# A vision tower of one layer: attention steps on two banks, and a new order of copies, masks and statistics

**Profile.** The page is one execution under the profiler, slowest core; times in us unless marked ns, Lnnn a source line. Parts: engine busy times, 40 slices in busy tenths (PEclk is TensorE's granted clock), DMA queues, the critical chain, the costliest instruction groups (busy, mean ns, idle before and its releaser), DMA issues.

```text
span 222.0 us, 5645 instructions
## 1 busy us (share of the span) xinstructions
PE 204.4 (92%) x2227; PEld 187.1 (84%) x2227; DVE 159.7 (72%) x450; ACT 103.7 (47%) x235; POOL 33.7 (15%) x42
## 2 busy tenths in 40 slices
PE   7999699979789799999999999999999898889994
PEld 3776699967688799899989998999899788779894
DVE  3003449899899896989698969796988798576634
ACT  1202024404426940793079317931794576366470
POOL 9000219720012001200120002000201000101000
PEclk9999799999999999999999999999999999999999
DMA  6997725263341351430130022012201121010011
GB/s 165 356 361 258 233 55 227 55 151 54 34 148 42 33 177 46 46 128 35 40 36 2 35 52 27 1 38 49 25 0 38 35 28 15 0 38 0 0 40 53
DMA packets 35802, 17.52 MB, mean 79 GB/s; under 512 B 28096, under 2 KB 33088, under 8 KB 35776
## 3 DMA queue, kind: packets, MB, share of 16 engines
q1 hardware_dynamic: 34464, 14.77, 25.9%
q10 hardware_dynamic: 1312, 2.39, 3.5%
HBM read 13.88 MB, written 3.27 MB: 77 GB/s over the span
## 4 chain that ended last, share of the span: by engine, by line
PE 62%; DVE 19%; ACT 6%; SPq 4%; issue 4%; DMA 4%; POOL 1%; DVEq 0%; ACTq 0%
PE d L274 38%; PE v L274 7%; PE s_ps L274 5%; PE a_ps L274 4%; DMA wqkv_raw<-wqkv 4%; DVE kbd_a L880 3%; PE a_ps L374 3%; SPq L213 2%; DVE wt_s L868 2%; DVE kbd_b L883 2%; SPq L214 2%; ACT pT L646 1%; PE v L305 1%; DVE st L826 1%; DVE ssum L858 1%
## 5 line engine op out<-in xcount | busy, mean ns | idle before, releaser
L1092 POOL TENSOR_TENSOR rstd<-ve,mhalf 128x2 f32<-128x2 f32 (+1 forms) x18 | 12.6, 700 | 170.4 <-DVE ve L830 170.3
L274 PE MATMUL d<-wf,x_s 128*128 128x192 f32 x156 | 29.7, 344 | 2.4 <-DVE wf L912 2.4
L274 PE MATMUL d<-xT,win_s 128*128 128x256 f32 x230 | 30.1, 286 | 1.5 <-DVE wt_s L955 0.8
L274 PEld LDWEIGHTS d<-xT,win_s 128*128 128x128 f32 x230 | 28.1, 188 | 2.8 <-issue 1.0
L274 PEld LDWEIGHTS d<-wf,x_s 128*128 128x128 f32 x156 | 26.7, 200 | 3.4 <-DVE wf L912 2.9
L642 ACT ACTIVATE pexp<-ssub 128x408 f32<-128x408 f32 x16 | 8.7, 544 | 37.4 <-DVE ssub L852 37.4
L947 DVE TENSOR_TENSOR gl_lo<-pinv_s,gl_hi 128x512 fp32r<-128x512 f32 (+1 forms) x26 | 17.5, 678 | 12.1 <-ACT gl_hi L703 12.1
L699 ACT ACTIVATE pinv_s<-d,bin_s 128x256 f32<-128x256 f32 x46 | 19.1, 466 | 6.1 <-PE d L274 5.6
L274 PE MATMUL d<-w_s,gl_hi 128*128 128x384 f32 x90 | 21.0, 350 | 0.0
L880 DVE TENSOR_SCALAR kbd_a<-kT,mask_s 128x272 f32<-128x272 f32 x64 | 18.6, 364 | 0.0
L274 PE MATMUL d<-xT,wqkv_s 128*128 128x256 f32 (+1 forms) x115 | 17.6, 293 | 0.0
(11 more groups left out here) (129 smaller groups left out, 403.4 us busy)
## 6 DMA issues: line engine op xcount, KB each, us to landing
x_s<-xt SPq DMA_DIRECT2D x6, 768.0 KB, 6.6
wt_s<-wt SPq DMA_DIRECT2D x8, 288.0 KB, 4.8
x_s<-xt ACTq DMA_DIRECT2D x2, 768.0 KB, 6.1
v_dram<-wt_s SPq DMA_DIRECT2D x8, 192.0 KB, 2.0
vbd<-v_dram SPq DMA_DIRECT2D x96, 16.0 KB, 2.0
out_p<-wt_s SPq DMA_DIRECT2D x8, 192.0 KB, 1.9
pinv_s<-pinvt SPq DMA_DIRECT2D x8, 128.0 KB, 5.7
wqkv_raw<-w ACTq DMA_DIRECT2D x1, 576.0 KB, 3.7
```

Source lines behind the costliest of these rows:

```text
L274: return pe.matmul(out, lhsT, rhs, start=start, stop=stop)
L1092: pool.tensor_tensor(rstd[:, ln, at:at + n], ve[:, ln, at:at + n], mhalf[:, 0:n], ALU.pow).then_inc(pool_rstd, 1)
```

**Starting point.**

- median of three runs: 221.85 us (221.33 to 223.24)
- the profiled execution: 223.78 us
- its span in the profile: 222.0 us
- TensorE matmul busy (PE): 204.4 us, 92%
- VectorE busy (DVE): 159.7 us, 72%
- ScalarE busy (ACT): 103.7 us, 47%
- GpSimd busy (POOL): 33.7 us, 15%
- chain that ended last, by engine: PE 62%, DVE 19%, ACT 6%, SPq 4%, issue 4%, DMA 4%

**Task.**

```python
w = einsum('po,eco->ecp', pinv, proj_weight)           # fold: 1024 -> 256 pixels
h = einsum('bcipjq,ecpq->bije', patches, w) + bias     # 128 x 16 x 192
h = concat([cls, h])                                   # 128 x 17 x 192
q, k, v = layernorm(h) @ w_qkv + b_qkv                 # 12 heads of 16
h = h + softmax(q @ k.T / sqrt(16)) @ v @ w_out + b_out
out = h + gelu(layernorm(h) @ w_in + b_in) @ w_ffn_out # 192 -> 768 -> 192
```

**Modification.**

- Attention steps with an odd number now all use bank `v_ps[0]`, the others `a_ps`; the waits before the transposes of the probabilities, and before the values that use `v_ps[0]`, follow from that.
- TensorE: the transposes of the probabilities of `s1` come ahead of the second turn and of the projections; the turn of the next group comes behind the first half of the second feed-forward product.
- ScalarE: the probabilities of `s1` are copied ahead of the context of `s0`, the turned activations and q and k; from turn 2 on the exponential comes ahead of the copy of the next group's turned activations.
- VectorE: the folded weights are copied first, ahead of the class statistics and the split of the qkv weights; in the loop the masks and the context of `s1` come ahead of the next group's statistics, and its normalisation comes between the first and the second low half of the hidden layer; the next group's low half comes behind the softmax sum.

```diff
--- before.py
+++ after.py
@@ -144,7 +144,7 @@
 
         def attn_bank(s):
 
-            return v_ps[0] if s == 1 else a_ps
+            return v_ps[0] if s % STEPS == 1 else a_ps
 
         def turn_bank(p):
             return v_ps[1] if p >= 2 else d_ps[0]
@@ -345,7 +345,9 @@
                 if s == 1:
                     pe.wait_ge(dve_h, TILES * 3 + 1)
                 if s >= 2:
-                    pe.wait_ge(act_ct, s)
+                    pe.wait_ge(act_ct, s - 1)
+                if s % STEPS == 1 and v_early(s // STEPS + 1):
+                    pe.wait_ge(dve_val, s // STEPS + 2)
                 for tl in range(2):
                     for hf in range(2):
                         last = pe.transpose(attn_bank(s)[0:HK, (tl * 2 + hf) * P:(tl * 2 + hf + 1) * P],
@@ -423,7 +425,7 @@
                 pe.wait_ge(act_x1, p + 1)
                 pe.wait_ge(dve_lo, p + 1)
                 if f == 2 and v_early(p):
-                    pe.wait_ge(act_ct, 2)
+                    pe.wait_ge(act_ct, STEPS * (p - 1))
                     pe.wait_ge(dve_val, p)
                 if f < 2 and p == 0:
                     pe.wait_ge(dve_h, 2 * TILES)
@@ -478,7 +480,7 @@
             for t in range(TILES):
                 embed_group(0, t)
             pe.wait_ge(dve_cls_xn, 1)
-            pe.wait_ge(small_in, 16 * 3)
+            pe.wait_ge(small_in, 16 * 7)
             turn(d_ps[3], xn1, 0, 0).then_inc(pe_cls_t, 1)
             embed_group(1, 0)
             pe.wait_ge(dve_cls_lo, 1)
@@ -513,10 +515,10 @@
                 if i == 1:
                     c_transposes(0)
                     c_transposes(1)
+                if i >= 2:
+                    second_ffn(i - 2, 0)
                 if prj:
                     turn_group(p)
-                if i >= 2:
-                    second_ffn(i - 2, 0)
                 if 2 <= i < G - 1:
                     second_ffn(i - 2, 1)
                 if d == 0:
@@ -544,20 +546,17 @@
                     project_group(p, 2)
                 elif i == G - 1:
                     second_ffn(i - 2, 1)
+                p_transposes(s1)
                 if emb and i >= 2:
                     turn_second(d)
                 c_transposes(s0)
-                if not emb:
+                if i == 1:
+                    project_group(p, 2)
+                if not emb or i == 1:
                     turn_second(d)
                 if emb and i >= 2:
                     project_group(p, 1)
-                if i == 1:
-                    project_group(p, 2)
-                    turn_second(d)
-                if i == G - 2:
-                    project_group(p, 0)
-                p_transposes(s1)
-                if emb:
+                if prj:
                     project_group(p, 0)
                 if i == G - 1:
                     pe.wait_ge(act_ct, s0 + 1)
@@ -767,23 +766,23 @@
                     c_out(s0)
                     c_out(s1)
                     continue
-                if prj:
+                if i == 1:
                     high_1(p)
                 exp(s0)
+                if prj and i >= 2:
+                    high_1(p)
                 p_out(s0)
                 if i in (1, G - 2):
                     qk_out(p, 1)
                 exp(s1)
+                p_out(s1)
                 if not emb or i == 1:
                     c_out(s0)
                 high_2(d)
                 if emb and i >= 2:
                     c_out(s0)
                     qk_out(p, 1)
-                if i == G - 2:
-                    qk_out(p, 0)
-                p_out(s1)
-                if emb:
+                if prj:
                     qk_out(p, 0)
                 if d == 0:
                     act.wait_ge(late_in, 16 * 3)
@@ -900,17 +899,17 @@
                 for m in range(2):
                     ins = dve.memset(qT[:, r, m, QT:QW], 0.0)
             ins.then_inc(dve_init, 1)
+            for n in range(4):
+                dve.wait_ge(pe_fold, n + 1)
+                dve.tensor_copy(wf[:, n // 2].rearrange("p c e -> p (c e)")[:, (n % 2) * 288:(n % 2 + 1) * 288],
+                                fold_ps[n][:, 0:288]).then_inc(dve_fold, 1)
+            dve.wait_ge(spread_in[0], 16 * 2)
+            stats(lambda t: hcls, 0, 1)
             dve.wait_ge(act_w, 1)
             for to, at, n in QKV_COLS:
                 ins = dve.tensor_tensor(wqkv_s[:, 2:4, to:to + n], wqkv_raw[:, :, at:at + n],
                                         wqkv_s[:, 0:2, to:to + n].bitcast(F32), ALU.subtract)
             ins.then_inc(dve_w, 1)
-            dve.wait_ge(spread_in[0], 16 * 2)
-            stats(lambda t: hcls, 0, 1)
-            for n in range(4):
-                dve.wait_ge(pe_fold, n + 1)
-                dve.tensor_copy(wf[:, n // 2].rearrange("p c e -> p (c e)")[:, (n % 2) * 288:(n % 2 + 1) * 288],
-                                fold_ps[n][:, 0:288]).then_inc(dve_fold, 1)
             normalise(lambda t: hcls, xn1, 0, 1, ("cls", 0)).then_inc(dve_cls_xn, 1)
 
             def embedded(a, t):
@@ -998,12 +997,14 @@
                     context(s1, summed)
                     continue
                 softmax_top(s0)
-                if prj:
+                if i == 1:
                     low_1(p)
                 if i >= 2:
                     finished(i - 2, 0)
                 if i >= 2:
                     summed = softmax_sum(s0)
+                if prj and i >= 2:
+                    low_1(p)
                 if 2 <= i < G - 1:
                     finished(i - 2, 1)
                 dve.wait_ge(pool_hb, d + 1)
@@ -1027,18 +1028,14 @@
                     softmax_top(s1)
                 if i not in (1, G - 1):
                     softmax_top(s1)
-                if emb:
-                    if i >= 2:
-                        embedded(a, 1)
-                    norm_stats_1(a)
+                if emb and i >= 2:
+                    embedded(a, 1)
                 if i == G - 2:
                     values(p)
                 if i == 1:
                     values(p)
                 low_2(d)
                 summed = softmax_sum(s1)
-                if emb:
-                    norm_1(a)
                 if prj:
                     masks(p)
                 if i == G - 1:
@@ -1051,7 +1048,11 @@
                 context(s1, summed)
                 if i == G - 1:
                     normalise(lambda t: h2[:, i % 2, 0, :], xn2, 1, 1, ("early", 0), at=2).then_inc(dve_xn2, 1)
+                if emb:
+                    norm_stats_1(a)
                 low_gelu(d, 0)
+                if emb:
+                    norm_1(a)
                 low_gelu(d, 1)
                 if i < G - 1:
                     low_gelu(d, 2)
```

**Outcome.** Run time went up by 6.2%.

The changed kernel takes 236.0 us in the median of four runs (234.04 to 236.55), against 221.59 us: the ratio is 1.062, with a 95% interval of 1.053 to 1.070. The profiled execution took 236.51 us. These are lines of its page: the span, the busy time of TensorE, the granted clock in 40 slices, and the chain that ended last.

What follows compares the result with a forecast made beforehand. It took TensorE as the limit in the middle turns, busy 21.62 of 22.01 us. Its terms, -3.2 + 3.0 + 1.3 + 1.5 = +2.6 us, gave 224.4 us, range 218 to 228.

Steps and rivals of the forecast that it cites:

- a new wait of TensorE: Middle turns: statistics and normalisation ahead of VectorE's low halves make TensorE wait about 1 us, net +0.6 a turn, +3.0 over five.
- Turn 1: TensorE reaches the second turn later because it first waits for the second exponential: about +1.3 us.
- The last two turns: On ScalarE the probability copy (about 0.6 us) stands ahead of the context copy on the last-ending chain: about +1.5 us together.
- The start's gain: Folded weights copied first: TensorE's 2.45 us wait shrinks to about 0.4, the embedding matmuls partly speed up: -3.2 us.
- The rival: VectorE finishes the masks early enough that low halves are never waited for: about 217.5 us; chance of faster 0.27.

**Why the prediction was wrong: right direction, costs taken far too small.**

The main cause of the slowdown is that the next group's statistics were put ahead of the low halves of the hidden layer on VectorE (the remainders that it subtracts, which TensorE needs for the second feed-forward product); with the statistics alone put back the kernel takes 224.7 us instead of 236.0. The second cause is that the second step's probabilities go first on TensorE and ScalarE; with that order alone put back it takes 228.7 us. With the probability order and both the statistics and the normalisation put back it takes 221.6 us, as before (221.3 to 221.6). That kernel keeps the earlier copies of the folded weights, alone worth 0.6 us, and its middle turns took 22.2 us against 22.0. So what is left of the change costs little; which part of it costs these 0.25 us a turn was not tested.

- **That the statistics would turn into a new wait of TensorE was right; its size was not.** The prediction charged 1.25 us for the statistics and 0.57 us for the normalisation, took VectorE to come about 0.45 us later, found a wait of about 1 us a turn, and net +0.6 us a turn. Measured were +1.74 us (23.73 against 21.99 us), +7.0 us over the four middle turns alone, and the third low half ended 1.3 us later in its turn (19.7 against 18.4 us). The step that failed is the price of the two operations: it had no term for the inverse root that GpSimd computes between them, and priced both as if GpSimd were idle. In a middle turn VectorE stood idle 0.66 us for the inverse root, which ran beside a low half and took 1.06 us (0.70 us elsewhere), and the normalisation ran beside GpSimd's addition to the residual and took 1.26 us (0.66 us where nothing ran beside it). The two longer times, 0.36 and 0.60 us, make an estimated 0.96 us a turn; no run changed them alone. With only the statistics early enough, all this went: TensorE was busy 87.32 of 87.38 us in four turns.
- The Trainium skill says, on the page "SBUF — State Buffer", section "SBUF: two separate sides", that VectorE and GpSimd share a pair of ports, which the one that starts first holds for its whole instruction while the other blocks; of VectorE's operations this concerns those in a mode that uses two ports, and those with two inputs from SBUF where GpSimd's operation reads SBUF. The trace agrees that the two hold each other up: in one turn the first normalising instruction took 0.97 us while GpSimd's addition ran, the second, after it, 0.37 us. It does not show a whole instruction blocked: the first ended 0.12 us behind the addition, and the inverse root 0.55 us behind the low half beside it, sooner than the 0.37 and 0.70 us that they take elsewhere.
- **That ScalarE waits for a buffer of the raw hidden values was not in the prediction, and it does not matter.** TensorE's wait in the trace names ScalarE's high half (0.93 us), which waited for VectorE's first low half. With four buffers instead of two the wait moved to VectorE's low halves (1.47 us) and the four middle turns took 94.93 us instead of 94.91.
- **Turn 1 was put at +1.3 us, with +0.6 us more for the low halves, and cost 6.2 us in the profile.** The wait for the exponential (2.31 us) was foreseen, but sized too small: with the statistics alone put back, and this wait still there, the turn took 21.78 us at full clock, 1.9 us more than before (19.88), which go with the probability order. The wait for the low halves came on top: in the kernel with four raw buffers the same stretch ran at 1.00 and took 23.55 us, 3.7 us more than before. The other 2.5 us go with the clock, which had a mean of 0.87 in the profile, between its levels of 1.2 and 2.4 GHz.
- **The last two turns were put at +1.5 us and cost 3.9 us in the profile.** The prediction counted the copy on ScalarE (0.6 us). It left out that TensorE's context transposes and second turn now stand behind the wait for the exponential (1.04 us in turn 6), so the context copy came 1.77 instead of 0.45 us after the exponential's start. The end ran at a mean clock of 0.96 and took 38.3 us; with the statistics put back it ran at 1.00 and took 37.0, so the order costs 2.6 us in the two turns and the clock 1.3. With the order put back both stretches are as before (16.96 and 35.64 us).
- **The start's gain was put at -3.2 us; alone it is worth 0.6 us.** The wait for the folded weights shrank nearly as forecast, from 2.45 to 0.55 us (forecast 0.4). The step that failed is the rest, about 1.2 us that were to come back in the 24 embedding matmuls: it read a typical gain off one execution. The profiled one of before took 223.8 us, two above its median, and had these matmuls at half clock (0.50 from 26 to 28 us), which runs at a mean clock of 1.00 can't have had for long. With only this part changed they took 4.17 instead of 5.85 us, but in that execution the clock fell to 0.50 later, from 44 to 46 us, behind the wait for the first scores. The median fell from 221.64 to 221.08 us; at equal mean clock the spans fell by about 0.9 us (1.00) and 1.8 us (0.992), going by the middles of their ranges. Why the runs at 1.00 gain only half of the 1.9 us by which the wait shrank was not settled.
- **The rival, that the low halves would never be waited for (put at 217.5 us, though its own terms, 3.2 us and four times 0.4 us off 221.85, give 217.1), did not come true as the kernel stood.** Its condition was met once the statistics stood early, at 224.7 us, with the delays of turns 1, 6 and 7 left.

So the sum failed in its sizes more than in its terms: the prediction added +5.8 us of new waits (3.0 + 1.3 + 1.5), and the profiles of before and after differ by +17.1 us behind the start (6.2 + 7.0 + 1.2 + 2.7), of which about 3.9 us are clock that not every execution pays. What it left out altogether is the wait for the inverse root, and the work on TensorE that stands behind the exponential in the last two turns.

**What to carry to other kernels.**

When an operation is moved on an engine that is not the limit, the question is which consumer stands behind it: price it by the longest chain that it heads (here statistics, inverse root on another engine, normalisation, and only then two low halves), not by its own time. An instruction that waits, put earlier in an in-order list, delays all that stood ready behind it; look for the rows that were ready before the one that is moved ahead. And a gain at a place where the profiled execution was slow should be checked against the spread of the plain runs first.

**What the runs showed of the hardware.**

A wait of the same length can cost clock in one execution and none in another. TensorE waited 2.31 us for the exponential in turn 1 of the changed kernel and 2.32 us in the kernel with only the statistics put back. These windows show the granted clock behind it, first two windows of the changed kernel, then one of the other (the seventh figure is the clock):

```profile
63.50:67.00 3.50, 3.50 (x22) 3.43 (x19) 0.59 (x2) 1.43 (x5) 0.00 (x0) 0.59 0.02 5
...
79.00:81.00 2.00, 2.00 (x9) 2.00 (x7) 1.91 (x5) 0.84 (x3) 0.00 (x0) 0.50 0.00 0
```

```profile
63.41:65.50 2.09, 2.09 (x19) 2.09 (x20) 0.45 (x4) 0.94 (x3) 1.49 (x2) 1.00 0.00 0
```

The clock fell to 0.59 on the mean behind the wait in the first, stayed full in the second, and ten equal value products took 1.90 us, as shown above, and 1.34 us:

```profile
64.25 1.34 PE L274 MATMUL d<-wqkv_s,xT 128*128 128x192 f32 x10
```

In the first it fell once more in the same turn, to 0.50 from 79 to 81 us, behind the waits for the low halves: half of full speed, 1.2 GHz. The four runs of the changed kernel had mean clocks of 0.978 to 1.00 and spans of 232.2 to 234.7 us. The loss itself is not the clock's: the run at 1.00 (232.2 us) still lies 11.8 us above the longest span of before at 1.00 (220.4 us). The Trainium skill says, on the page "TensorE: Matmul & The Clock Gate", section "Part 1: The HAM clock gate (the "warmup" mystery)", that TensorE's clock gate passes either half or all of the clock. The trace agrees: windows inside a fall show 0.50, and means such as 0.59 or 0.87 come from windows that hold both levels.

In turns 1 to 5 of the changed kernel each normalising instruction of 128x192 that ran beside GpSimd's addition took 0.97 to 0.98 us (five of them), and every other one 0.37 to 0.38 us.
